# Graph layer with expert look-up: one table of message sums in place of two used in turn

## The diff under test

There is one table of sums. Every scatter waits until the scatter of the tile before it has landed. The node stage loads one table for each tile and has no sum of two; the place that the second load shared with another buffer is now two buffers.

```diff
-        agg_d = [nc.dram_tensor(f"agg{k}_d", (NODES + R, D), f32, kind="Internal").ap() for k in range(2)]
+        agg_d = nc.dram_tensor("agg_d", (NODES + R, D), f32, kind="Internal").ap()
...
-                for a in agg_d:
-                    pool.dma_start(a[NODES:NODES + R, :], zero[:, :]).then_inc(n_zero, 16)
-                    for t in range(NT):
-                        pool.dma_start(rows_of(a, t), zero[:, :]).then_inc(n_zero, 16)
-                pool.wait_ge(n_zero, 16 * 2 * (NT + 1))
+                pool.dma_start(agg_d[NODES:NODES + R, :], zero[:, :]).then_inc(n_zero, 16)
+                for t in range(NT):
+                    pool.dma_start(rows_of(agg_d, t), zero[:, :]).then_inc(n_zero, 16)
+                pool.wait_ge(n_zero, 16 * (NT + 1))
...
-                            wait_alone(pool, e_sc[t % 2], 16 * (t // 2 + 2 * i))
+                            wait_alone(pool, e_sc, 16 * (t + 4 * i))
...
                             pool.indirect_dma_start(
-                                out=agg_d[t % 2], out_offset=bass.IndirectOffsetOnAxis(ap=six[:, k:k + 1], axis=0),
+                                out=agg_d, out_offset=bass.IndirectOffsetOnAxis(ap=six[:, k:k + 1], axis=0),
...
-                                .then_inc(e_sc[t % 2], 16)
+                                .then_inc(e_sc, 16)
...
-                                dve.wait_ge(e_sc[p % 2], 16 * ((p - HS - LAG) // 2 + 2 * i + 1))
+                                dve.wait_ge(e_sc, 16 * (p - HS - LAG + 4 * i + 1))
...
-                            for r in range(2):
-                                need(dve, e_sc[r], 16 * (t // 2 - 1 + 2 * i))
+                            need(dve, e_sc, 16 * (t - 2 + 4 * i))
...
-        A, at = carve(at, R, 2, D)
-        MU = A[:, 1, :]
+        A, at = carve(at, R, D)
+        MU, at = carve(at, R, D)
...
-                    need(sp, m_h, u)
-                    for k, table in enumerate(agg_d):
-                        sp.dma_start(A[:, k, :], rows_of(table, u)).then_inc(m_in, 16)
+                    need(sp, m_T, u)
+                    sp.dma_start(A, rows_of(agg_d, u)).then_inc(m_in, 16)
...
-                def node_sum(u):
-                    dve.wait_ge(m_in, 32 * (u + 1))
-                    dve.tensor_tensor(A[:, 0, :], A[:, 0, :], A[:, 1, :], ALU.add).then_inc(m_ag, 1)
...
-                    pe.wait_ge(m_ag, u + 1)
+                    pe.wait_ge(m_in, 16 * (u + 1))
                     need(pe, m_hT, u)
-                    transposes(banks[2], A[:, 0, :]).then_inc(m_T, 1)
+                    transposes(banks[2], A).then_inc(m_T, 1)
```

More of the change, by code:

```diff
@@ L366, in gnn_peer_kernel @@
         e_u, e_c, e_v, e_ln, e_r, e_h = (sem(n) for n in ("e_u", "e_c", "e_v", "e_ln", "e_r", "e_h"))
-        e_hT, e_ms, e_ix, e_sc, e_sci = sem("e_hT"), sem("e_ms"), sem("e_ix"), sems("e_sc", 2), sem("e_sci")
+        e_hT, e_ms, e_ix, e_sc, e_sci = sem("e_hT"), sem("e_ms"), sem("e_ix"), sem("e_sc"), sem("e_sci")
         e_dcol = sem("e_dcol")
@@ L464, in step @@
                             pool.indirect_dma_start(
-                                out=agg_d[t % 2], out_offset=bass.IndirectOffsetOnAxis(ap=six[:, k:k + 1], axis=0),
+                                out=agg_d, out_offset=bass.IndirectOffsetOnAxis(ap=six[:, k:k + 1], axis=0),
                                 in_=H[:, k, D:2 * D] if plain else msum[:, k, :], in_offset=None,
                                 bounds_check=NODES + R - 1, oob_is_err=True, compute_op=ALU.add)\
-                                .then_inc(e_sc[t % 2], 16)
+                                .then_inc(e_sc, 16)
                     run(pool, step, first=-2)
-                    for k in range(2):
-                        pool.wait_ge(e_sc[k], 16 * (ET // 2))
+                    pool.wait_ge(e_sc, 16 * ET)
                 @block.scalar
@@ L510, in step @@
                             act.wait_ge(e_S, n - 7)
-                            need(act, e_sc[t % 2], 16 * ((t - 4) // 2 + 2 * i + 1))
+                            need(act, e_sc, 16 * (t - 3 + 4 * i))
                             act.activation(msum[:, t % 4, :], Sb[t % 2][0:R, :], ACT.Copy).then_inc(e_ms, 1)
@@ L619, in gnn_peer_kernel @@
         m_in, m_in2 = sem("m_in"), sem("m_in2")
-        m_Tx, m_xT, m_ag, m_T, m_aT, m_3, m_x = (sem(n) for n in ("m_Tx", "m_xT", "m_ag", "m_T", "m_aT", "m_3", "m_x"))
+        m_Tx, m_xT, m_T, m_aT, m_3, m_x = (sem(n) for n in ("m_Tx", "m_xT", "m_T", "m_aT", "m_3", "m_x"))
         m_u, m_c, m_v, m_ln, m_r, m_h = (sem(n) for n in ("m_u", "m_c", "m_v", "m_ln", "m_r", "m_h"))
@@ L980, in finish @@
                     assert n[0] == FIN
-                NODE_PARTS = (node_sum, node_x, node_clamp, node_mish, node_y, None, node_x2, node_xf)
+                NODE_PARTS = (None, node_x, node_clamp, node_mish, node_y, None, node_x2, node_xf)
                 def output(t, s):
@@ L990, in _ @@
                 dve.wait_ge(c_wlate, 160)
-                node_sum(0)
                 node_rest(0)
@@ L994, in _ @@
                     look_up_head(0, h)
-                    if h == 4:
-                        node_sum(1)
                 finish(0, 0)
@@ L1020, in tile @@
                             look_up_head(t + 1, 2 * h - 1)
-                        if node and h != 5:
+                        if node and h not in (0, 5):
                             NODE_PARTS[h](t + 2)
```

## What the kernel has to compute

```python
def _L0_gnn_ref(x, edge_index, edge_attr, W1, b1, ...):
    src, dst = (edge_index[0], edge_index[1])
    edge_feat = jnp.concatenate([x[src], x[dst], edge_attr], axis=-1)
    h = mish(edge_feat @ W1 + b1)
    messages = mish(h @ W2 + b2)
    agg = jax.ops.segment_sum(messages, dst, num_segments=x.shape[0])
    u = mish(jnp.concatenate([x, agg], axis=-1) @ W3 + b3)
    out = u @ W4 + b4
    y = x + out
    ...
x = x + _L0_gnn_ref(_layernorm(x, axis=-1), edge_index, edge_attr_64, ...)
x = x + _L0_ffn_ref(_layernorm(x, axis=-1)[None], ...)[0]
```

## Baseline

| | before |
|---|---|
| time, median of 3 runs | 2054.99 us (2054.61 to 2060.59) |
| profiled execution: time, span | 2055.98 us, 2054.2 us |
| busy share PE, DVE, ACT, POOL | 87%, 72%, 53%, 67% |
| edge stage, 131 to 960 us: busy PE, DVE, ACT, POOL | 770.4, 652.6, 739.0, 646.4 us |
| last stage, 1030 to 2054 us: busy PE, DVE, ACT, POOL | 874.5, 713.0, 295.4, 691.0 us |
| DMA: edge stage, last stage | 169 GB/s, 339 GB/s |
| scatter (L464), 450 to 890 us, from its start to landing, min/median/max | 4.8/5.0/5.6 us |

### Its profile

The page is one execution under the profiler, slowest core; times in us unless marked ns, Lnnn a source line. Parts: engine busy times, 40 slices in busy tenths (PEclk is TensorE's granted clock), DMA queues, the critical chain, the costliest instruction groups (busy, mean ns, idle before and its releaser), DMA issues.

```text
span 2054.2 us, 26744 instructions
## 1 busy us (share of the span) xinstructions
PE 1786.1 (87%) x5262; PEld 837.6 (41%) x5262; DVE 1472.6 (72%) x3926; ACT 1078.8 (53%) x1779; POOL 1373.2 (67%) x1186
## 2 busy tenths in 40 slices
PE   7759999999999999995869897979797979798877
PEld 3324444444444444442434343535353535353432
DVE  6856888888887888884366776767676777676854
ACT  1167998998999999895113232323232323232221
POOL 2075888888888888883055777767676767676774
PEclk9979999999999999998889999999898999899998
DMA  9785888888888888885067999999999999998997
GB/s 347 267 295 129 166 171 168 168 170 168 170 168 170 172 166 171 168 168 81 31 251 274 357 347 358 347 342 364 344 344 338 329 348 345 344 346 328 390 389 276
DMA packets 177597, 527.71 MB, mean 257 GB/s; under 512 B 22142, under 2 KB 33278, under 8 KB 176096
## 3 DMA queue, kind: packets, MB, share of 16 engines
q0 software_dynamic: 145600, 475.08, 76.2%
q1 hardware_dynamic: 29488, 47.25, 6.6%
q10 hardware_dynamic: 2416, 4.46, 0.6%
HBM read 465.94 MB, written 60.76 MB: 256 GB/s over the span
## 4 chain that ended last, share of the span: by engine, by line
PE 30%; DVE 10%; issue 6%; DMA 4%; ACT 1%; POOL 1%; DVEq 0%; POOLq 0%; ACTq 0%; SPq 0%
PE bank L1144 16%; PE bank L1040 4%; PE bank L1087 4%; PE bank L1099 4%; DMA wide<-in_w_du,w 4%; DVE wide L1009 2%; DVE wide L912 1%; POOL wide L747 1%; DVE w L963 1%; DVE wide L970 1%; DVE wide L968 1%; DVE w L971 1%; PE bank L1034 1%; DVE w L958 1%; DMA wide<-agg_d 1%
## 5 line engine op out<-in xcount | busy, mean ns | idle before, releaser
L747 POOL DMA_INDIRECT wide<-in_w_du,w x620 | 670.3, 1081 | 375.2 <-PE bank L1144 149.9
L1144 PE MATMUL bank<-wide 128*128 128x512 f32 x1240 | 578.4, 625 | 94.4 <-ACT wide L869 94.4
L604 PE MATMUL bank<-w,wide 128*128 128x512 f32 x1360 | 621.2, 600 | 0.0
L1009 DVE SCALAR_TENSOR_TENSOR wide<-wide 128x512 f32<-128x512 f32 x620 | 405.6, 694 | 168.1 <-DMA wide<-in_w_du,w 158.4
L1144 PEld LDWEIGHTS bank<-wide 128*128 128x128 f32 x1240 | 245.0, 200 | 415.8 <-issue 276.0
L604 PEld LDWEIGHTS bank<-w,wide 128*128 128x128 f32 x1360 | 245.3, 190 | 308.1 <-issue 307.9
L464 POOL DMA_INDIRECT agg_d<-wide x170 | 289.6, 1704 | 68.0 <-issue 26.5
L869 ACT ACTIVATE wide<-ident,w 128x128 f32<-128x128 f32 x640 | 212.8, 393 | 210.8 <-DVE w L1016 117.3
L450 POOL DMA_INDIRECT wide<-P_d,wide x170 | 204.9, 1205 | 135.8 <-DVE wide L536 84.9
L561 DVE SCALAR_TENSOR_TENSOR wide<-wide 128x1024 f32<-128x1024 f32 (+1 forms) x174 | 209.1, 1201 | 63.0 <-ACT wide L494 62.8
L491 ACT ACTIVATE wide<-wide 128x1024 f32<-128x1024 f32 (+1 forms) x174 | 179.3, 1031 | 95.6 <-DVE wide L522 89.1
(11 more groups left out here) (114 smaller groups left out, 1606.7 us busy)
## 6 DMA issues: line engine op xcount, KB each, us to landing
wide<-in_dst_row SPq DMA_DIRECT2D x10, 1088.0 KB, 10.6
wide<-in_w_du,w POOLq DMA_INDIRECT x620, 6.2
agg_d<-wide POOLq DMA_DIRECT2D x22, 256.0 KB, 18.2
wide<-in_ea_t SPq DMA_DIRECT2D x85, 64.0 KB, 3.3
wide<-in_x SPq DMA_DIRECT2D x20, 256.0 KB, 6.7
wide<-agg_d SPq DMA_DIRECT2D x20, 256.0 KB, 4.2
w1a<-in_W SPq DMA_DIRECT2D x4, 1024.0 KB, 11.5
wide<-P_d,wide POOLq DMA_INDIRECT x170, 4.4
```

Of the source, the lines that this page charges most:

```text
L604: last = pe.matmul(Wb[t % 2][0:R, :], hT[:, t % 2, k, 0:R], w2[:, k, :], start=(k == 0), stop=(k == KC - 1))
L747: pool.indirect_dma_start(out=ring[k], out_offset=None, in_=w_du, in_offset=bass.IndirectOffsetOnAxis(ap=idx[:, s, j:j + 1], axis=0), boun ...
L1009: dve.scalar_tensor_tensor(junk[:, j % 2, :], ring[j % RING][:, 0:D], 1.0, xc[:, s, :], ALU.mult, ALU.mult, accum_out=inner[:, h % 2, k:k ...
L1144: pe.matmul(banks[s][0:R, :], dg[:, j % DSLOTS, 0:R], ring[j % RING][:, D:2 * D], start=(j == 0), stop=(j == PICKS - 1)).then_inc(f_pe, 1)
```

## Expected

The prediction took GpSimd's issue order to bound the edge stage, replaced by a 5.7 us wait for each landing: +151 us, less about 3, about 3 and 8 us saved, net +137 us, so 2192 us, range 2140 to 2235 us.

## Measured

Slower: a run takes 8.4% more time than it did.

The kernel takes 2229.51 us (median; 2226.18 to 2235.94) against 2057.79 us of the kernel before in the same comparison: ratio 1.0837, 95% interval 1.0808 to 1.0865, slower by 172 us. The forecast was 2192 us in a range of 2140 to 2235 us. The profiled execution took 2232.05 us, its span is 2230.3 us.

The account below looks back on a forecast made before the run.

Parts of the forecast that it names:

- What bounds the edge stage: Edge stage: GpSimd's scatter and two gathers set 4.84 us a tile; waiting for the last landing becomes the cycle instead.
- The length of the cycle: Edge stage: landing and wake-up, mean 5.75 us at the stage's end, taken as 5.7 us a tile.
- an emptier queue: Edge stage: the queue is a little emptier, so 5.7 us was taken against the mean of 5.75 us.
- the 963 us plus 10 us of the forecast: Edge stage: 169 steps after the first scatter at 138.9 us take 963 us; weight loads at the start some 10 us.
- 151 us: End of edge stage: the last scatter starts at 1112 us in place of 961.11 us, +151 us.
- The rows that the forecast went by: End of edge stage, kernel before, no gathers left: scatters released by the previous landing, 5.50 and 6.00 us later.
- The saving in the node stage: Last stage: transposes waited 27.0 us for VectorE's sum; 8 us of it counted as lying on the path.
- The 3 us forecast for the first two node tiles: Two first node tiles: the change saves about 3 us there.
- The zeroing: Zeroing of the tables: one table less to zero saves about 3 us.
- The sum: Whole kernel: edge-stage loss of 151 us less the savings, net +137 us, giving 2192 us.
- the forecast's own 14 us of savings: Whole kernel: about 3 us zeroing, about 3 us first two node tiles, 8 us transposes in the last stage.
- The strongest way to the other side: Edge stage: scatter lands within 4 us, wait hides behind gathers, kernel takes about 2040 us; chance of faster 0.04.

## Review

### Why the prediction was right in direction, and which of its terms were off

**The main cause.** With one table each scatter has to wait for the landing of the scatter right before it, so landing and restart (6.08 us a tile) replace GpSimd's own work (4.84 us a tile) as what sets the pace of the edge stage. The wait alone shows it: with both tables, both loads and the sum kept, and only this wait moved from the scatter two back to the scatter one back, the kernel took 2268.7 us against 2053.64 us, the scatters came every 6.08 us, and the last one started at 1174.5 us against 961.1 us. That the sums share one table adds nothing: with that wait, a scatter landed 4.9 us after its start with one table and with two, and the scatters came every 6.08 us in both.

**What bounds the edge stage: right.** The forecast said that GpSimd's issue of a scatter and two gathers set 4.84 us a tile and that a wait for the last landing would take its place. In the kernel before, each scatter and each gather started 0.30 us behind the one ahead of it on GpSimd. In the kernel after, the idle time before a scatter is 1.51 us, and the others stay at 0.30 us. The other engines have more idle time too: TensorE was busy for 418.71 of 440 us before and for 363.23 of 438 us after, in the middle of the edge stage.

**The length of the cycle: mechanism right, size off.** The forecast took 5.7 us from the last scatters of the kernel before, 5.50 and 6.00 us apart, and assumed that an emptier queue would shorten it. The landing hardly moved (5.0 to 4.9 us), and in the loop the scatters came every 6.08 us, 1.2 us behind each landing. So 169 steps took 1034 us, not the 963 us plus 10 us of the forecast: the last scatter started 210 us later than before, not 151 us.

The rows that the forecast went by are not like those of the loop. VectorE's passes there were half as wide (0.69 to 0.74 us, where those in the loop take 1.23 us), and with passes of that width the kernel after has short cycles at its end too: 5.50 us between the scatters at 1143.80 and 1149.30 us, against 6.11 us between those at 1125.86 and 1131.97 us, beside full passes. The pass starts when a scatter lands, and the next scatter waits for the same landing. From its start to the end of GpSimd's part of that next scatter are 2.2 us with the half pass, 2.65 us with the full one, and 2.8 us in a step of the loop. With GpSimd's wait for the landing put behind its other two waits, it is 2.7 us: the restart was 0.95 us, the scatter took 1.83 us on GpSimd in place of 1.61 us, and the kernel took 2221.25 us, 8 us less by the medians. That the pass holds GpSimd up is not shown, as no run took the pass away from the landing or shortened it; what the rows show is that the two go together.

**The saving in the node stage: on the path, and forecast too small.** The forecast saw TensorE's transposes wait 27.0 us for VectorE's sum within 750 us of the last stage and counted 8 us of it as lying on the path, without a reason for that share. The seven steps of the last stage that hold these seven waits took 34.6 us less, more than the waits themselves; where the other 7.6 us come from stays open. The 3 us forecast for the first two node tiles did not come: from the start of the last scatter to the second transposes of the third node tile it was 154.1 us before and 155.6 us after. With the new node stage and the old edge stage the kernel took 2021.06 us against 2053.64 us, 33 us less. With one pass of VectorE put back in front of the transposes, and still one load, it took 2057.91 us. The wait of TensorE in the middle of an ordered queue was the cost, not the second load.

**The zeroing: about right.** Half as many zero stores were to give 3 us. The first scatter started at 137.3 and 137.4 us in the two profiled kernels with one table, and at 138.9, 140.7, 141.0 and 141.1 us in the four with two tables, 1.5 to 3.8 us later.

**The sum.** The forecast was +151 - 14 = +137 us; the two spans show +210 - 34 = +176 us, the medians +172 us. Both terms were too small, and as they have opposite signs part of the error cancelled: the measured time is in the range, 6 us under its upper end. That is luck in part. With the 210 us of the edge stage and the forecast's own 14 us of savings the sum would have been 2251 us, above the range. The strongest way to the other side, a scatter that lands within 4 us so that the wait hides behind the gathers, is refuted by the 4.6 us of the fastest landing between 451 and 889 us.

The Trainium skill, "DMA: Bandwidth & Descriptors", section "Anatomy of one DMA — SWDGE (gpsimd) path", puts the fixed part of a DMA that GpSimd issues at about 2.0 us, most of it the receipt of the last write, and the rest at bytes over 436 GB/s; for the 256 KB of a scatter that is 2.6 us, an estimate. The trace has 4.9 us from the start, and 3.3 us behind the 1.6 us that GpSimd spends on the scatter, which is more than the estimate. In the kernel before it is 3.3 us too (5.0 less 1.68 us), although the DMA share was 0.82 there and is 0.65 after, which agrees with a fixed part, though it does not show how large that part is.

The same page, section "Rules for kernel authors", says that while an accumulating DMA is under way another DMA's write to the same bytes can be lost, and that one has to wait for the earlier one's semaphore. No run here shows that; it is why one table without the wait was not tried.

### What to carry to other kernels

When a chain of read-add-write transfers is ordered one behind the other, compare landing plus restart (here 6.1 us) with the issuing engine's work per step (4.84 us): two targets in turn hide the landing, and a second load of the result costs next to nothing. Before you take apart such a scheme to save the sum at its end, look for the sum's own cost: here all of it (33 us) was that TensorE waited for VectorE in the midst of an ordered queue. That asks first for another place of that pass or of the transposes, with both tables kept, which no run here tried. And before you take a cycle's length from a few rows at the end of a stage, look whether the other engines do there what they do in the loop: here 5.50 us at the end stood against 6.08 us in the loop.

### What the runs showed that was not expected

- The landing of one scatter released VectorE at once (608.06 us, landing at about 608.0 us), but GpSimd's next scatter began at 609.27 us. With GpSimd's wait for the landing put behind its other two waits, the restart shrank by about 0.25 us and the scatter grew from 1.61 to 1.83 us.
- TensorE's granted clock in the middle of the edge stage was 1.00 in the kernel before (busy 418.71 of 440 us) and 0.93 in the kernel after (busy 363.23 of 438 us), a mean between the levels of 2.4 and 1.2 GHz. The matmuls with W2 took 628 ns in place of 599 ns there. TensorE was idle for 75 of 438 us there and GpSimd's cycle of 6.08 us was the limit, so nothing in these rows says that the clock cost time.
- A second load of 256 KB for each node tile, in a stage with a DMA share of 0.91 and 339 GB/s, left no trace in the time: without it, but with the pass of VectorE kept, the kernel took 2057.91 us (ratio 1.0017, interval 0.9995 to 1.0039).
